# Convolution sweeps of four images on one core: products as 64x64 quarter tiles of the non-zero blocks

**Profiler page.** One profiled execution on the slowest core, in us unless ns is written; L12 is line 12 of the kernel. 1 busy time (PEld: TensorE's weight loads), 2 busy tenths in 40 slices (PEclk: granted clock), 3 DMA queues, 4 the chain that ended last, 5 costly groups with the idle time before them and its releaser, 6 DMA issues. The chain is left out here.

```text
span 2576.9 us, 115913 instructions
## 1 busy us (share of the span) xinstructions
PE 2483.8 (96%) x46044; PEld 2388.2 (93%) x46044; DVE 1794.6 (70%) x5625; ACT 1222.0 (47%) x2611; POOL 337.8 (13%) x461
## 2 busy tenths in 40 slices
PE   1899999999999999999899999999999999998999
PEld 1299999999999999999899999999999999998983
DVE  7966666666666666677666666666666666777996
ACT  0766663222233333377666652222333333576977
POOL 1520000000000000065100000000000000544445
PEclk9999999999999999999999999999999999998999
DMA  7710001222450000097600002222800000350006
GB/s 273 215 52 0 0 0 42 61 61 61 92 52 0 0 3 2 0 261 163 192 9 0 0 23 61 61 60 62 102 0 0 0 0 0 90 139 1 4 4 262
DMA packets 324012, 155.09 MB, mean 60 GB/s; under 512 B 155473, under 2 KB 319826, under 8 KB 319826
## 3 DMA queue, kind: packets, MB, share of 16 engines
q1 hardware_dynamic: 321600, 153.41, 23.2%
q10 hardware_dynamic: 2322, 0.53, 0.1%
HBM read 70.00 MB, written 50.33 MB: 47 GB/s over the span
## 5 line engine op out<-in xcount | busy, mean ns | idle before, releaser
L962 PE MATMUL banks<-x_row,w_taps 128*64 128x124 f32 (+2 forms) x40640 | 2200.5, 270 | 6.0 <-DVE x_row L1222 4.1
L962 PEld LDWEIGHTS banks<-x_row,w_taps 128*64 128x64 f32 x40640 | 2198.6, 135 | 7.9 <-issue 5.2
L1231 DVE SCALAR_TENSOR_TENSOR x_row<-banks,sweep_nbias,biased_row 128x128 f32<-128x128 f32 x2032 | 713.9, 351 | 714.3 <-PE banks L962 689.3
L709 ACT ACTIVATE biased_row<-state,sweep_bias 128x256 f32 (+1 forms) x762 | 512.8, 673 | 1041.1 <-DVE state L1234 606.8
L705 ACT ACTIVATE biased_row<-state,aff,gn_a 128x64 f32 (+1 forms) x1016 | 364.4, 429 | 184.0 <-DVE state L1240 181.1
L1234 DVE SCALAR_TENSOR_TENSOR state<-banks,sweep_nbias,biased_row 128x128 f32 (+1 forms) x1016 | 444.4, 437 | 0.0
L593 POOL TENSOR_TENSOR state<-state,stripe_a 128x256 f32<-128x256 f32 x96 | 66.8, 734 | 1982.8 <-DVE state L1234 1962.5
L1240 DVE SCALAR_TENSOR_TENSOR state<-banks,sweep_nbias,biased_row 128x64 f32 (+1 forms) x1016 | 237.3, 275 | 0.1
L1240 DVE SCALAR_TENSOR_TENSOR turn_ring<-banks,sweep_nbias,biased_row 128x64 f32<-128x64 f32 x1016 | 237.3, 276 | 0.0
L1020 PE MATMUL banks<-stripe_b,state 64*64 64x112 f32 x2048 | 91.2, 317 | 0.0
L1020 PEld LDWEIGHTS banks<-stripe_b,state 64*64 64x64 f32 x2048 | 81.6, 246 | 9.8 <-issue 9.8
(11 more groups left out here) (151 smaller groups left out, 940.7 us busy)
## 6 DMA issues: line engine op xcount, KB each, us to landing
state<-turn_ring SPq DMA_DIRECT2D x512, 64.0 KB, 1.9
resid<-state SPq DMA_DIRECT2D x94, 256.0 KB, 3.8
state<-x_in SPq DMA_DIRECT2D x16, 1024.0 KB, 20.8
stripe_a<-resid SPq DMA_DIRECT2D x32, 512.0 KB, 5.2
stripe_b<-resid SPq DMA_DIRECT2D x32, 512.0 KB, 5.6
out_y<-state SPq DMA_DIRECT2D x16, 1024.0 KB, 4.0
res<-resid SPq DMA_DIRECT2D x32, 256.0 KB, 7.2
resid<-state SPq DMA_DIRECT2D x16, 512.0 KB, 6.8
```

The lines of the kernel that those rows point to most:

```text
L709: nc.scalar.activation(as_cells(n, biased_row[:, k, :, :]), cells(n, slice(0, B), i, k, g), ACT.Identity, bias=sweep_bias[:, n:n + 1]).the ...
L962: last = nc.tensor.matmul(out_ps[blk, :, lo:hi], w_taps[:, n % 2, s, blk], x_row[c][src][:, :, s + lo:s + hi], start=at == 0, stop=at == T ...
L1231: nc.vector.scalar_tensor_tensor(x_row[c][par][:, :, 2:2 + HALF], ps, nb, br, ALU.max, ALU.add).then_inc(row_ready[c], 1)
```

**Starting point.**

| | before |
|---|---|
| median of the runs | 2578.16 us |
| span of the profiled execution | 2576.9 us |
| PE busy | 2483.8 us (96%), 46044 instructions |
| PE busy in the sweeps' products (L962) | 2200.5 us, 40640 instructions |
| DVE busy | 1794.6 us (70%), 5625 instructions |
| ACT busy | 1222.0 us (47%) |
| POOL busy | 337.8 us (13%), 461 instructions |
| granted TensorE clock | 9 tenths or more in 39 of 40 slices, 8 in one |

**Computes.**

```python
def _sweep(x, w, b, axis, reverse):            # block 1; block 2 is the same without bias
    rows = jnp.moveaxis(x, axis, 0)
    if reverse: rows = rows[::-1]
    def step(prev, row):
        new = row + jax.nn.relu(_conv1d(prev, w, b))   # 9 taps along the row, 64x64 channels
        return (new, new)
    _, rest = jax.lax.scan(step, rows[0], rows[1:])
    ...
x = x + _L0_conv_ref(_gn(x), ...)   # normalisation, two 1x1 convolutions
x = x + _L1_conv_ref(_gn(x), ...)   # four sweeps
x = x + _L2_conv_ref(_gn(x), ...)   # four sweeps
x = x + _L3_conv_ref(_gn(x), ...)   # linear attention, two 1x1 convolutions
```

**Patch.** A product is now one 64 x 64 block with one image: the input half `row` and the output half `v` of the partitions choose a quarter of the array. Zero blocks are left out, so an image has 9 + 9 calls in a row of the picture, and the whole row 72 calls, 18 for each quarter. In images 2 and 3 the parity that lies in the upper partitions changes from row to row (a second table `w_crossed` holds the weights for it), so each quarter has five taps for two images and four for the other two. The two input halves add into the same PSUM cells one after the other: calls of half 1 run 11 slots of 18 behind those of half 0 (seen from the next row, `BEHIND` = 7 of its slots), and wait for the half 0 of their image by a semaphore. Every image has its own PSUM bank, its own semaphores and its own VectorE instruction (64 columns). VectorE writes `x_row` alone; GpSimd copies it to `state` or the ring in one instruction of 256 columns for each row (in the second half of each block's last sweep VectorE still stores images 2 and 3). Because images 2 and 3 lie crossed in every second row, the DMAs that store the residual, turn rows, load stripes and write the output are cut into more and smaller pieces. Some SBUF buffers are laid over others, and a small GpSimd stage moves to the start.

```diff
+    IN_TURN = (0, 2, 1, 3)
+    SLOTS, BEHIND = 18, 7
...
-        x_row = [[sb(f"x_row{c}{k}", [P, 2, PADDED]) for k in range(2)] for c in range(2)]
+        x_row = sb("x_row", [P, 2, B, PADDED])
...
+        w_crossed = sb("w_crossed", [P, 2, TAPS2, P])
...
+        def conv_out(par, b):
+
+            return bank[4 * par + b][:, 0:HALF]
+
+        def second_pair_out(par):
+
+            return pair[2 * par + 1][:].rearrange("p (b n) -> p b n", b=2)[:, :, 0:HALF]
...
-                    sp.wait_ge(conv_done[1], STEPS * (n - 1))
+                    sp.wait_ge(conv_done[3], STEPS * (n - 1))
                 for q in range(2):
                     for r in range(2):
                         taps = [(s, 2 * s + q - r) for s in range(TAPS2) if 0 <= 2 * s + q - r <= 8]
                         s0, t0, cnt = taps[0][0], taps[0][1], len(taps)
-                        sp.dma_start(w_taps[q * C:(q + 1) * C, n % 2, s0:s0 + cnt, r * C:(r + 1) * C],
-                                      D["taps"][n, :, t0:t0 + 2 * cnt - 1:2, :]).then_inc(taps_loaded[n % 2], 16)
...
+            def cross_rows(j):
+
+                at = slice(j * CR // 2, (j + 1) * CR // 2)
+                stored = resid.rearrange("hp (u c) r (g b w) -> u c hp r g b w", u=2, g=2, b=B)
+                sp.wait_ge(resid_stored[j], 16)
+                for u in range(2):
+                    for g in range(2):
+                        sp.dma_start(state_b[u * C:(u + 1) * C, at, 1, g, 2:4, :],
+                                     stored[1 - u, :, at, 1, g, 2:4, :]).then_inc(rows_crossed[j], 16)
...
-                            sp.dma_start(state_b[q * C:(q + 1) * C, hp, s, :, :, :],
-                                         turn_ring[s * C:(s + 1) * C, k, q, :, :, :]).then_inc(pair_turned[k], 16)
+                            sp.dma_start(state_b[q * C:(q + 1) * C, hp, s, :, 0:2, :],
+                                         turn_ring[s * C:(s + 1) * C, k, q, :, 0:2, :]).then_inc(pair_turned[k], 16)
+                            sp.dma_start(state_b[q * C:(q + 1) * C, hp, s, :, 2:4, :],
+                                         turn_ring[q * C:(q + 1) * C, k, (q + s) % 2, :, 2:4, :]).then_inc(pair_turned[k], 16)
...
-            with sp.Fori(0, CHUNKS) as j:
+            out_rows = out.rearrange("p (hp s n) -> p hp s n", s=2, n=ROW)
+            out_cells = out.rearrange("p (hp s g b w) -> p hp s g b w", s=2, g=2, b=B, w=WH)
+            for j in range(CHUNKS):
+                at = slice(j * CR // 2, (j + 1) * CR // 2)
                 sp.wait_ge(ffn_added, j * B + (WIDE + B))
-                sp.dma_start(out[:, bass.ts(j, CR * ROW)], state[:].rearrange("p (j r) g b w -> p j (r g b w)", r=CR)[:, j, :]
-                             ).then_inc(out_stored, 16)
-            sp.wait_ge(out_stored, 16 * CHUNKS)
+                sp.dma_start(out_rows[:, at, 0, :], state_b[:, at, 0, :, :, :].rearrange("p hp g b w -> p hp (g b w)")).then_inc(out_stored, 16)
+                for g in range(2):
+                    sp.dma_start(out_cells[:, at, 1, g, 0:2, :], state_b[:, at, 1, g, 0:2, :]).then_inc(out_stored, 16)
+                    for v in range(2):
+                        sp.dma_start(out_cells[(1 - v) * C:(2 - v) * C, at, 1, g, 2:4, :],
+                                     state_b[v * C:(v + 1) * C, at, 1, g, 2:4, :]).then_inc(out_stored, 16)
+            sp.wait_ge(out_stored, 16 * 7 * CHUNKS)
...
+            def store_row(n, i, k, g, images=slice(0, B), ring=0):
+
+                pool.wait_ge(row_ready[3], i * 2 + (hbase(n) + k + (0 if sweeps[n][2] else 1)))
+                src = x_row[:, slot(n, k), images, 2:2 + HALF]
+                pool.sem_inc(store_begun, 1)
+                new = turn_ring[:, ring, 1 - k, :, images, :] if n % 4 == 1 else cells(n, images, i, k, g)
+                nc.gpsimd.tensor_copy(new, as_cells(n, src)).then_inc(row_stored, 1)
...
-            def conv(n, c, k, hcount):
+            def product(n, k, row, v, at, ready, done):
 
                 par, src = slot(n, k), slot(n, 1 - k)
-                out_ps = bank[2 * c + par][:, 0:2 * HALF].rearrange("p (b w) -> p b w", b=2)
-                pe.wait_ge(row_ready[c], hcount)
-                for at, s in enumerate(TAP_ORDER):
-                    lo, hi = max(0, EDGE - s), min(HALF, HALF + EDGE - s)
-                    for q in range(2):
-                        blk = slice(q * C, (q + 1) * C)
-                        last = nc.tensor.matmul(out_ps[blk, :, lo:hi], w_taps[:, n % 2, s, blk], x_row[c][src][:, :, s + lo:s + hi],
-                                                start=at == 0, stop=at == TAPS2 - 1)
-                last.then_inc(conv_done[c], 1)
+                for b in IN_TURN:
+                    swapped = b >= 2 and src == 1
+                    e, o = (1 - row if swapped else row), (1 - v if b >= 2 and src == 0 else v)
+                    taps = [s for s in TAP_ORDER if 0 <= 2 * s + e - o <= 8]
+                    if at < len(taps):
+                        break
+                    at -= len(taps)
+                if len(taps) == TAPS2 and at == 0:
+                    if row == 0:
+                        pe.wait_ge(row_ready[b], ready)
+                    else:
+                        pe.wait_ge(upper_half_done[b], done)
+                    pe.sem_inc(product_begun, 1)
+                s = taps[at]
+                lo, hi = max(0, EDGE - s), min(HALF, HALF + EDGE - s)
+                blk = slice(row * C, (row + 1) * C)
+                ins = nc.tensor.matmul(conv_out(par, b)[v * C:(v + 1) * C, lo:hi],
+                                       (w_crossed if swapped else w_taps)[blk, n % 2, s, o * C:(o + 1) * C],
+                                       x_row[blk, src, b, s + lo:s + hi],
+                                       start=row == 0 and at == 0, stop=row == 1 and at == len(taps) - 1)
+                if at == TAPS2 - 1:
+                    ins.then_inc(conv_done[b] if row else upper_half_done[b], 1)
+
+            def conv_rows(now, before):
+
+                for p in range(SLOTS):
+                    for v in (1, 0):
+                        if before and p < BEHIND:
+                            product(*before[:2], 1, v, SLOTS - BEHIND + p, *before[2:])
+                        if now and p >= BEHIND:
+                            product(*now[:2], 1, v, p - BEHIND, *now[2:])
+                    for v in (0, 1):
+                        if now:
+                            product(*now[:2], 0, v, p, *now[2:])
 
             def sweep(n):
-                rev = sweeps[n][2]
-                before = hbase(n) + (0 if rev else 1)
-                pe.wait_ge(taps_loaded[n % 2], 64 * (n // 2 + 1))
-                for c in range(2):
-                    conv(n, c, 1, before)
+                before = hbase(n) + (0 if sweeps[n][2] else 1)
+                done = STEPS * n
+                pe.wait_ge(taps_loaded[n % 2], 128 * (n // 2 + 1))
+                conv_rows((n, 1, before, done + 1), (n - 1, 1, 0, done) if n % 2 else None)
                 with pe.Fori(1, PAIRS) as i:
-                    for k in range(2):
-                        for c in range(2):
-                            conv(n, c, k, i * 2 + (before + k - 1))
+                    conv_rows((n, 0, i * 2 + (before - 1), i * 2 + done), (n, 1, 0, i * 2 + (done - 1)))
+                    conv_rows((n, 1, i * 2 + before, i * 2 + (done + 1)), (n, 0, 0, i * 2 + done))
+                if n % 2:
+                    conv_rows(None, (n, 1, 0, STEPS * (n + 1)))
...
-                def step(i, k, c, g, ring=0):
+                        dve.wait_ge(pair_turned[k], 128 * (PAIRS // 2) * (layer + 1))
+                    for b in IN_TURN:
+                        nc.vector.tensor_copy(x_row[:, 0, b, 2:2 + HALF], cells(n, slice(b, b + 1), 0, 0, 0)[:, 0, :]).then_inc(row_ready[b], 1)
+
+                def step(i, k, g, late=False, due=()):
                     par = slot(n, k)
-                    dve.wait_ge(conv_done[c], i * 2 + (n0 + k))
-                    if c == 0:
-                        dve.wait_ge(biased_row_ready, i * 2 + (r0 + k))
-                    ps = bank[2 * c + par][:, 0:2 * HALF].rearrange("p (b w) -> p b w", b=2)
-                    br = biased_row[:, k, 2 * c:2 * c + 2, :]
-                    nc.vector.scalar_tensor_tensor(x_row[c][par][:, :, 2:2 + HALF], ps, nb, br,
-                                                   ALU.max, ALU.add).then_inc(row_ready[c], 1)
-                    if along == "W":
-                        last = nc.vector.scalar_tensor_tensor(cells(n, slice(2 * c, 2 * c + 2), i, k, g), ps, nb, br,
-                                                              ALU.max, ALU.add)
-                    else:
-                        for b in range(2):
-                            im = 2 * c + b
-                            new = turn_ring[:, ring, 1 - k, :, im, :] if turning else cells(n, im, i, k, g)
```

(135 more changed lines are left out.)

154 lines of the change are left out of this document (72 added, 82 removed).

**Forecast.** The prediction took TensorE to bound the sweeps: 2578 us, less 185 us for zero blocks left out, plus 10 us for stalls, DMA pieces and output, gives 2403 us; it set 2395 us, range 2325 to 2510 us.

**Effect.** New time over old: 1.3557, so slower.

The changed kernel takes 3495.57 us (median of four runs, 3493.14 to 3498.35) against 2577.74 us before: the ratio is 1.3557, 95% interval 1.3538 to 1.3576. It is 918 us slower, where 2395 us was forecast.

The account below looks back on a forecast made before the run.

Parts of the forecast that it names:

- the sweeps were bound by TensorE: In the sweeps: TensorE busy 2200.5 us, idle 6.0 us, so 2.166 us a row; VectorE only waits for it.
- the 0.736 us that bounded it: GpSimd's copy of 256 columns a row: should take less than an addition's 0.736 us and fit beside a row.
- 64x64 products run four at a time: TensorE's sweeps: products take the array's four quarters in turn, 13.8 ns a record, 144 records in 1.98 us a row.
- a burst of 32 in the last block: Last block's 64x64 products on 64 columns: 32 records in 0.64 and 0.65 us, the source of the record price.
- The gain from the two zero blocks: TensorE's rows: zero blocks left out save 0.18 us a row, 185 us over 1016 rows, the whole gain.
- Which just fits: Hand-overs in a row: estimated 0.25 and 0.6 us fit the 8 slots, 0.88 us, left of 18.
- stalls by statistics: Last sweep's second half: statistics between evictions cost some stalls; 10 us together with smaller DMA pieces and output.
- The smaller DMA pieces and the output add a little: DMAs and output: a small addition, 10 us together with the stalls from statistics.
- The way to the other side: TensorE's queue stands at its waits: hand-overs 1.2 us, 2.3 us a row, about 2725 us; slower had chance 0.16.

**Why the prediction was wrong.**

The main cause of the slowdown is the hand-over inside TensorE between the two input halves of an image. Both halves add into the same PSUM cells, so half 1 waits on a semaphore for half 0. From the start of the last half-0 record to the first half-1 product the trace shows 0.368 us; the same two lie 0.22 us apart where nothing waits, and a late wait stops all products behind it, those of the other three images too. It happens up to four times a row at 0.12 to 0.15 us each. With separate PSUM cells and no such wait (and so without the sum of the two halves) the kernel took 3055.88 us and not 3495.57, 440 of the 918 us less; with the halves one slot further apart (a slot, 0.117 us, is one product in each of the four quarters of the array), and nothing else changed, 3221.17 us.

The Trainium skill (TensorE: Matmul & The Clock Gate, Part 3: Packing small matmuls — row/col tiling) says that matmuls are "strict FIFO, no reordering", only weight loads being pulled ahead. The trace agrees: at the wait of 301.3 us the products of every image stood for 127 ns.

Point by point:

- **That the sweeps were bound by TensorE, and VectorE and GpSimd had room: right.** VectorE fell from 70% to 40% busy, and GpSimd's copy of a row took 0.40 to 0.53 us, under the 0.736 us that bounded it.
- **That 64x64 products run four at a time: right in kind, short in size.** The forecast took 13.8 ns a record (a product leaves two) and 1.98 us a row from a burst of 32 in the last block. In the sweeps dense records start 14.6 ns apart, 2.10 us a row, against 2.16 us before. The gain from the two zero blocks is 0.06 us a row and not 0.18: a record of 63 columns occupies its quarter for 58 ns, where a record of 126 columns occupied its half of the array for 108 ns, so twice the columns cost less than twice the time.
- **"Which just fits": the step that failed.** The forecast added up the two hand-overs, 0.25 us between the halves and 0.6 us through VectorE, and compared the sum with eight free slots of a row's 18, 0.88 us. The slots are not shared: the schedule gives two of them to the hand-over between the halves and six to VectorE. Even the forecast's own 0.25 us does not fit two slots of 0.11 us. The first gap was too short and the second had slack, as the 274 us gained by moving one slot show. The first hand-over was also under-sized: after the last record's 58 ns in its quarter it takes 0.31 us and not 0.25. And in the sum a late hand-over had no price, while each one stops the whole queue.
- **The edge of the loop was not in the forecast.** Before, a branch of 0.208 us in TensorE's sequencer left no hole in the starts (the largest gap at it was 78 to 101 ns). After, products stop for 0.27 us at the branch: the last wait ends 0.12 us before the end of the body, so the sequencer has no lead. With no wait between the halves they still stop for 0.22 us; whether the row's other waits or the 288 loads and products to be issued in 2.1 us keep it from getting ahead is not shown. Edges and the restart behind them are about 0.2 us a row: with no wait between the halves a row still took 2.32 us where dense slots are 2.10 us, and 2.22 us with half the edges.
- **"The smaller DMA pieces and the output add a little": wrong, by issue and not by bytes.** The forecast gave them, together with stalls by statistics, 10 us. A turning sweep (the second of each block, whose rows DMAs turn for the next axis) needs eight issues of 0.747 us for a pair of rows in SyncE's queue, which is 3.1 us a row whatever TensorE does; it stayed there (3.14 us) when the other sweeps fell to 2.4 us without the wait between the halves, and ran at 2.37 us when half of the issues were left out too. In all the turning sweeps are 247 us of the 918 us (part of it would also have come from the hand-overs). The end shows the same: seven issues for each 16th of the output where there was one. The last VectorE instruction ends at 3462.4 us and the span at 3496.5 us; before it was 2572.5 and 2576.9 us.
- **The way to the other side named the right mechanism**, a queue standing at its waits, and made it 2.3 us a row and 2725 us, where 2.89 us and 3495.57 us were measured. It had a chance of 0.16. It lacked the branch, SyncE's issues and that each wait stops all four chains.

The order of size: hand-over between the halves 440 us (measured, by taking it away), the turning sweeps' issues up to 247 us, and the rest the loop's edges and the first pass through longer code, the boundaries of the sweeps (19 us) and the output (31 us). They overlap, so they were not measured as a sum.

The timeline of SyncE's queue at the very end of the changed kernel, long after the last product of TensorE at 3461.5 us:

```profile
3489.70 0.60 SPq L538 DMA_DIRECT2D out_y<-state  x1
3490.34 0.54 SPq L540 DMA_DIRECT2D out_y<-state  x1
3490.92 1.70 SPq L542 DMA_DIRECT2D out_y<-state  x2
3492.67 0.61 SPq L540 DMA_DIRECT2D out_y<-state  x1
3493.32 1.28 SPq L542 DMA_DIRECT2D out_y<-state  x2
```

The queue issues without a pause, 5 us for each 16th of the output, until the end. Before, a 16th was one issue, every 3.4 us in step with the last block's computation.

**What to carry to other kernels.**

Price a schedule with semaphores by each hand-over in its own gap, not by the sum of the slack: on an in-order engine the shortest gap stalls every chain. Cutting work into smaller instructions to leave out a tenth of it pays only if the small ones keep their rate, and here their longer code, waits at the loop's end and more DMA issues cost many times the gain. Where a queue issues DMAs for every row, multiply issues by the issue time first (here 0.75 us) and compare with the row.

**What the runs showed of the hardware that was not expected.**

- **Code size of a loop.** With 2 or 4 rows in the body the page of the profile shows 70 and 107 instruction packets, with 6 rows 1007 of 16.4 KB (16.50 MB). From 2 to 4 rows, four more rows of 288 loads and products stand in each of eight sweeps, 9216 instructions, and the fetched bytes rose by 0.60 MB: about 65 bytes each. By that estimate a row is some 19 KB, and bodies of 37, 75 and 112 KB result, without the sequencer's own instructions. With the last, 100 of 160 passes read 8 to 10 packets each, about 147 KB, and 60 read none: in three sweeps every pass read, in the others mostly every second or third. The Trainium skill (Runtime: NRT & Kernel Launch, Instruction fetch mechanics) gives TensorE an instruction memory of 128 KiB, refilled in blocks of 16 KiB, and a fetch at a taken branch whose target "isn't in the current 2-page window". The packets' size agrees with the blocks. A window of two such pages does not agree with these runs: bodies of an estimated 37 and 75 KB were not read again. The body of an estimated 112 KB was, in most passes, though it is under 128 KiB; what decides in a single pass stays open.
- **The price of fetching.** Without the wait between the halves and with half of the turning DMAs, a pass of six rows took 13.07 us where the code stayed and 30.3 to 33.7 us in the first sweep, where it was read again at every pass. The holes between starts reached 5 us there, and the granted clock was 0.82 from 200 to 700 us, so part of the price is the clock.
- **Busy time hides start gaps.** TensorE was busy for 227.5 of 230 us in the first sweep and started products at 73% of the dense rate there (2.10 of 2.89 us a row).
